# Attention inputs rebuilt: stacked 64-row products, running mean by a scan, a ring of eight banks

**Profile.** The page is one execution under the profiler, slowest core; times in us unless marked ns, Lnnn a source line. Parts: engine busy times, 40 slices in busy tenths (PEclk is TensorE's granted clock), DMA queues, the critical chain, the costliest instruction groups (busy, mean ns, idle before and its releaser), DMA issues. The chain is left out here.

```text
span 437.1 us, 6948 instructions
## 1 busy us (share of the span) xinstructions
PE 358.0 (82%) x2278; PEld 224.8 (51%) x2278; DVE 295.0 (67%) x612; ACT 273.5 (63%) x444; POOL 136.0 (31%) x139
## 2 busy tenths in 40 slices
PE   3970039999999942799999997599999999999992
PEld 1550025858586831577777776454444444434330
DVE  0269867566666866899999982436676566777631
ACT  3696736565656729888888941165666656576670
POOL 0000052353536250566666644303113021110100
PEclk9996559999999965599999999569999999999999
DMA  1060000000000000000000000000001010010011
GB/s 40 28 234 1 0 1 1 0 0 0 0 0 1 1 1 0 1 1 1 2 1 1 1 2 2 0 0 1 13 12 25 1 25 8 17 24 10 16 25 23
DMA packets 8518, 5.73 MB, mean 13 GB/s; under 512 B 8080, under 2 KB 8208, under 8 KB 8360
## 3 DMA queue, kind: packets, MB, share of 16 engines
q1 hardware_dynamic: 8488, 5.34, 4.2%
HBM read 3.30 MB, written 2.04 MB: 12 GB/s over the span
## 5 line engine op out<-in xcount | busy, mean ns | idle before, releaser
L1353 POOL TENSOR_TENSOR cen<-cen,main 125x8 f32<-125x8 f32 x16 | 26.9, 1681 | 56.3 <-DVE cen L1605 29.2
L773 POOL TENSOR_TENSOR rstd<-var,main 125x8 f32<-125x8 f32 x8 | 13.0, 1640 | 85.1 <-DVE var L693 85.1
L962 POOL TENSOR_TENSOR turned<-ua,vb 128x250 f32<-128x250 f32 x32 | 26.1, 815 | 38.7 <-DVE vb L1100 38.7
L1384 ACT ACTIVATE h<-A,main 128x500 f32<-128x500 f32 x56 | 35.2, 671 | 3.1 <-PE A L1424 3.1
L1633 DVE TENSOR_TENSOR zg<-sto,G 128x500 f32<-128x500 f32 x32 | 21.6, 674 | 22.5 <-PE G L1472 14.4
L963 POOL TENSOR_TENSOR turned<-ua,vb 128x250 f32<-128x250 f32 x32 | 30.9, 965 | 0.0
L525 PE MATMUL in<-main,xn 125*128 125x125 f32 x32 | 5.8, 311 | 30.2 <-DVE xn L702 30.2
L1432 PE MATMUL A<-h,main 128*64 128x500 f32 x128 | 30.4, 595 | 0.0
L1528 ACT ACTIVATE sto<-A,main 128x500 f32<-128x500 f32 x32 | 21.4, 673 | 8.4 <-PE A L1432 8.4
L1398 POOL TENSOR_TENSOR key<-gw,key 125x64 f32<-125x64 f32 x8 | 2.6, 321 | 70.1 <-DVE key L1600 70.1
L1099 DVE TENSOR_TENSOR ua<-cs,at_ab 128x500 f32<-128x500 f32 x32 | 21.2, 662 | 3.9 <-ACT cs L984 3.9
(11 more groups left out here) (285 smaller groups left out, 1011.8 us busy)
## 6 DMA issues: line engine op xcount, KB each, us to landing
main<-main_pack SPq DMA_DIRECT2D x1, 2501.5 KB, 9.3
tower_out<-y SPq DMA_DIRECT2D x8, 125.0 KB
tower_out<-y SPq DMA_DIRECT2D x8, 124.0 KB
win<-windows SPq DMA_DIRECT2D x4, 148.4 KB
tok<-tok_pack SPq DMA_DIRECT2D x1, 129.0 KB, 2.1
```

The source lines that it names most:

```text
L962: g(x[:, 0, :], y[:, 0, :], z[:, 0, :], ALU.subtract)
L1353: nc.gpsimd.tensor_tensor(N.rstd[u % 2][:, :], N.var[u % 2][:, :], w("minus_half", HP), ALU.pow)\
L1384: x = nc.scalar.activation(dst[:, :], src, ACT.Relu, bias=bias)
```

**Old kernel.**

- time, median of 3 runs: 441.43 us (438.84 to 443.16)
- profiled execution: time, span: 438.88 us, 437.1 us
- busy over the span: PE, DVE, ACT, POOL: 358.0, 295.0, 273.5, 136.0 us
- one gate product on GpSimd (L794): 1.04 us
- attention inputs, first to last instruction: 55.5 to 158.0 us
- busy in 100 to 120 us: PE, DVE, ACT, POOL: 20.00, 12.67, 11.21, 10.38 us
- granted TensorE clock in 55 to 65 us, 65 to 70, 70 to 155: 0.50, 0.85, 1.00

**Computes.**

```python
def _L0_attn_ref(x, ...):
    pos_cos, pos_sin = (jnp.cos(pp), jnp.sin(pp))
    content = x @ mc_w + mc_b
...
    off_in = jnp.concatenate([x, jnp.broadcast_to(pp[None], (B, L, P))], axis=-1)
    ao = (gelu(off_in @ hop_w1 + hop_b1) @ hop_w2 + hop_b2).reshape(B, L, H, P + 1)
    center = jnp.tanh(ao[..., :P]) * PI
    width = jax.nn.sigmoid(ao[..., -1:]) * 2 + 0.1
    weights = jnp.exp(-0.5 * deltas ** 2 / (width ** 2 + 1e-06))
...
    key_ph = jnp.tanh(x @ cpe_w + cpe_b) * PI
    values = x @ ve_w + ve_b
    gate = jax.nn.sigmoid(gelu(x @ sg_w1 + sg_b1) @ sg_w2 + sg_b2)
    ctx = jnp.cumsum(x @ kce_w + kce_b, axis=1)
    pos = jnp.arange(1, L + 1, dtype=x.dtype).reshape(1, L, 1)
    storage_in = jnp.concatenate([x, ctx / pos], axis=-1)
    st_ph = jnp.tanh(gelu(storage_in @ ksk_w1 + ksk_b1) @ ksk_w2 + ksk_b2) * PI
    gv = values[:, :, None, :] * gate[..., None]
...
```

**Patch.** Each hidden layer's two halves of the 128 partitions are split: for either half p of the rows, one 64-row product with [ksk1 | hop1] (or [hop1 | ksk1]) gives the storage's hidden layer on 64 partitions and the hop's on the other 64, in a bank of its own. Content and value weights stand side by side and are multiplied in 64-row products, the storage product becomes two of 64 x 64, and the width products take 64 rows. The mean is a VectorE scan over the transposed tokens, scaled on GpSimd by 1/(l + 1). The hop's biases and positions, and the storage's bias, are added by VectorE, after which one Gelu per half serves both. The low part of half 0 stays on VectorE, that of half 1 goes to GpSimd, which also adds the layer norm's epsilon. PSUM is a ring of eight banks, each job taking the next one. The steps are unrolled from one list, IN_PLAN, whose second column is how many groups ahead a step runs; every engine executes its steps in the list's order. The diff without the removed lines of the stage, which stand above:

```diff
+    s["hk_add"] = [sb(f"hk_add{p}", [128, LP]) for p in range(2)]
     s["tabA"] = sb("tabA", [128, LP])
     s["pos"] = sb("pos_turns", [128, LP])
...
+        for p in range(2):
+            r = slice(64 * p, 64 * p + 64)
+            ch.tick(nc.vector.tensor_scalar(s["hk_add"][p][r, :], w("pos", 64, first=64 * p), 0.0, s["b_ksk"][r, :],
+                                            ALU.mult, ALU.add))
         ch.tick(nc.vector.tensor_tensor(s["r_out"][:, :], ps0[0:HP, 128:192], w("r_out", HP), ALU.add))
...
@@ -451,7 +450,10 @@
                              scale=-1.0)
         nc.scalar.activation(s["sind"][:, :], rest[0:HP, LP:], ACT.Sin)
         act.wait_ge(setup_products, 1)
-        nc.scalar.activation(s["hop_pos"][:, :], ps1[:, 0:LP], ACT.Identity, bias=w("b_hop1"))
+        for p in range(2):
+            r = slice(64 - 64 * p, 128 - 64 * p)
...
-def attention_inputs(nc, sb, bank, sem, w, s, table, split, hid, cen, key, sto, cont, val, wid, gat):
+IN_PLAN = [
+    ("mean", 4), ("lo0", 0), ("sq", 4), ("hop0", 1), ("scan", 2), ("sto", 0), ("cv", 2), ("root", 3), ("scale", 3),
+    ("key", 2), ("hopc1", 0), ("hop1", 1), ("gelu0", 1), ("wid0", 0), ("hi0", 1), ("cv0", 2), ("gelu1", 1),
+    ("tg", 0), ("var", 4), ("sg", 2), ("hi1", 1), ("cv1", 2), ("cen0", 0), ("cen1", 0), ("lo1", 0), ("key_t", 2),
+    ("wid1", 0), ("turn", 3), ("hk", 2), ("ksk2", 1), ("cms", 2), ("small", 1), ("sg_g", 2), ("hopc0", 1),
+    ("hx", 2), ("xt", 3), ("gat", 0), ("gv", 0),
+]
+IN_RING = 8
+IN_QUADS = NQ - 2
+IN_JOBS = {"turn": ("xt",), "hk": ("hop0", "hop1"), "key": ("key_t",), "sg": ("sg_g",), "cv": ("cv0", "cv1"),
+           "hopc0": ("cen0",), "hopc1": ("cen1",), "ksk2": ("sto",), "small": ("tg", "wid1")}
+IN_LOWS = {"lo0": "vector", "lo1": "gpsimd"}
+IN_WEIGHTS = (("widths", "scalar", ("tg", 6)),
+              ("reciprocals", "vector", ("gat", 6)),
+              ("weights", "scalar", ("cen1", 6)),
+              ("totals", "gpsimd", ("gv", 6)),
+              ("sums", "vector", ("wid1", 7)),
+              ("normalise", "vector", ("gat", 7)))
+
+
...
+        lead = -max(o for _, o in IN_PLAN)
+        order = [(name, at + o) for at in range(lead, NQ) for name, o in IN_PLAN if 0 <= at + o < NQ]
+        place = {step: n for n, step in enumerate(order)}
+        filled = {name: sem("in_filled_" + name) for name in IN_JOBS}
+        emptied = {job: sem("in_emptied_" + job) for jobs in IN_JOBS.values() for job in jobs}
+        bank_of, job_before, at = {}, {}, {}
+        for n, (name, u) in enumerate((name, v + o) for v in range(lead, NQ) for name, o in IN_PLAN if name in IN_JOBS):
+            for job in IN_JOBS[name]:
+                b = len(bank_of) % IN_RING
+                bank_of[job, u] = b
+                job_before[job, u] = at.get(b)
+                if 0 <= u < NQ:
+                    at[b] = (job, u)
+
+        (mean_step, eps_added, xc_ready, sq_ready, var_sum, rstd_ready, xn_ready, xb_ready, hx_done, scan_done, cm_ready,
+         wid_ready, gat_ready, gv_done) = (sem("in_" + n) for n in (
+             "mean_step eps_added xc_ready sq_ready var_sum rstd_ready xn_ready xb_ready hx_done scan_done cm_ready "
...
+        def tensor(pe, name, u):
+            k = u % 2
+            if name not in IN_JOBS:
+                return
+            for job in IN_JOBS[name]:
+                wait_bank(pe, job, u)
+            if name == "turn":
+                pe.wait_ge(xn_ready, u + 1)
+                for t, c in tile_of:
+                    x = nc.tensor.transpose(psum("xt", u)[:, c:c + HP], xn[k][:, t * 128:t * 128 + 128], w("ident", HP, 0, HP))
+            elif name == "hk":
+                pe.wait_ge(emptied["xt"], u + 1)
+                for p in two:
+                    r = slice(64 * p, 64 * p + 64)
+                    mm(psum(f"hop{p}", u)[:, 0:QF], w("hk1", 64, first=64 * p), xt[k][r, :], start=True, stop=False)
+                pe.wait_ge(cm_ready, u + 1)
+                for p in two:
+                    r = slice(64 * p, 64 * p + 64)
+                    x = mm(psum(f"hop{p}", u)[:, 0:QF], s["kskc"][r, :], cm[k][r, :], start=False, stop=True)
+            elif name in ("key", "sg"):
+                pe.wait_ge(emptied["xt"], u + 1)
+                x = mm(psum({"key": "key_t", "sg": "sg_g"}[name], u)[:, 0:QF], w(name + "1"), xt[k][:, :], start=True, stop=True)
+            elif name == "cv":
+                pe.wait_ge(emptied["xt"], u + 1)
+                for t, c in tile_of:
+                    for p in two:
+                        r = slice(64 * p, 64 * p + 64)
+                        x = mm(psum(f"cv{p}", u)[0:HP, t * 128:t * 128 + 128], xt[k][r, c:c + HP], w("mcve", 64, first=64 * p),
+                               start=True, stop=True)
+            elif name == "ksk2":
+                for p in two:
+                    pe.wait_ge(gelu_done[p], u + 1)
+                for p in two:
+                    r = slice(64 * p, 64 * p + 64)
+                    x = mm(psum("sto", u)[r, 0:QF], w("ksk2", 64, a=64 * p, b=64 * p + 64, first=64 * p), hk[k][p][r, :],
+                           start=True, stop=True)
+            elif name[0:4] == "hopc":
+                p = int(name[4])
+                pe.wait_ge(low_done[p], u + 1)
+                if u == 0:
+                    pe.wait_ge(hopc_split, 2)
+                for c in (hopc_high, hopc_low):
+                    x = mm(psum(f"cen{p}", u)[:, 0:QF], c[:, :].bitcast(F32R), hs[k][p][:, :].bitcast(F32R),
+                           start=c is hopc_high, stop=c is hopc_low)
+            elif name == "small":
+                for p in two:
+                    pe.wait_ge(gelu_done[p], u + 1)
+                pe.wait_ge(emptied["sg_g"], u + 1)
+                b0, b1 = psum("tg", u), psum("wid1", u)
+                for t, c in tile_of:
+                    mm(b0[0:HP, 32 + t * 2:34 + t * 2], sh[k][:, c:c + HP], w("sg2"), start=True, stop=True)
+                for t, c in tile_of:
+                    for p, b in enumerate((b0, b1)):
+                        r = hop_rows(p)
+                        x = mm(b[0:HP, t * H:t * H + H], hk[k][p][r, c:c + HP], w("hopw", 64, first=r.start), start=True, stop=True)
+            x.then_inc(filled[name], 1)
+
...
+        def scalar(act, name, u):
+            k = u % 2
+            if name == "sq":
+                act.wait_ge(xc_ready, u + 1)
+                wait(act, var_sum, u - 1)
+                f(sqx[k][:, :], xc[k][:, :], ACT.Square, scale=D ** -0.5).then_inc(sq_ready, 1)
+            elif name == "xt":
+                act.wait_ge(filled["turn"], u + 1)
+                if u >= 2:
+                    reader = last(("hk", "key", "sg", "cv"), u - 2)
+                    act.wait_ge(filled[reader], u - 1)
+                    act.wait_ge(scan_done, 2 * (u - 1))
+                f(xt[k][:, :], psum("xt", u)[:, 0:QF], ACT.Copy).then_inc(emptied["xt"], 1)
+            elif name == "key_t":
+                act.wait_ge(filled["key"], u + 1)
+                f(key[:, u * QF:u * QF + QF], psum("key_t", u)[:, 0:QF], ACT.Tanh, bias=w("b_cpe")).then_inc(emptied["key_t"], 1)
+            elif name == "sg_g":
+                act.wait_ge(filled["sg"], u + 1)
+                wait(act, filled["small"], u - 1)
+                f(sh[k][:, :], psum("sg_g", u)[:, 0:QF], ACT.Gelu, bias=w("b_sg1")).then_inc(emptied["sg_g"], 1)
+            elif name[0:4] == "gelu":
+                p = int(name[4])
+                act.wait_ge(emptied[f"hop{p}"], u + 1)
+                f(hk[k][p][:, :], hk[k][p][:, :], ACT.Gelu).then_inc(gelu_done[p], 1)
+            elif name[0:2] == "hi":
+                p = int(name[2])
+                act.wait_ge(gelu_done[p], u + 1)
+                wait(act, filled[f"hopc{p}"], u - 1)
+                r = hop_rows(p)
+                f(hs[k][p][r, :].bitcast(F32R), hk[k][p][r, :], ACT.Copy).then_inc(high_done[p], 1)
+            elif name[0:3] == "cen":
+                p = int(name[3])
+                act.wait_ge(filled[f"hopc{p}"], u + 1)
+                c = u * 2 * QF + p * QF
+                f(cen[:, c:c + QF], psum(f"cen{p}", u)[:, 0:QF], ACT.Tanh, bias=w("b_hopc")).then_inc(emptied[f"cen{p}"], 1)
+            elif name == "sto":
+                act.wait_ge(filled["ksk2"], u + 1)
+                f(sto[:, u * QF:u * QF + QF], psum("sto", u)[:, 0:QF], ACT.Tanh, bias=w("b_ksk2")).then_inc(emptied["sto"], 1)
+            elif name == "tg":
+                act.wait_ge(filled["small"], u + 1)
+                act.wait_ge(wid_ready, u + 1)
+                wait(act, gat_ready, u - 1)
+                f(tg[k][:, :], psum("tg", u)[0:HP, 32:40], ACT.Tanh, bias=s["b_sg2"][:, :], scale=0.5).then_inc(emptied["tg"], 1)
+
+        def lows(eng, ops, p, u):
+            k, r, o = u % 2, hop_rows(p), other_rows(p)
+            eng.wait_ge(high_done[p], u + 1)
+            ops(hs[k][p][o, :].bitcast(F32R), hk[k][p][r, :], hs[k][p][r, :], ALU.subtract).then_inc(low_done[p], 1)
+
```

(190 more changed lines are left out.)

238 lines of the change are left out of this document (12 added, 226 removed).

**Forecast.** TensorE bounds the stage before, GpSimd after, at about 9 us per group instead of 11.1. Eight groups save 8 x 2.1 = 17 us, less 4 or 5 for filling: about 12, giving 429 us, range 417 to 439.

**Outcome.** The edit saved 1.1% of the run time.

The changed kernel takes 437.83 us (median of 19 runs, 434.22 to 440.31); the kernel before took 443.19 us in as many runs beside it. The ratio is 0.9894, with a 95% interval of 0.9864 to 0.9924: 1.1% faster, some 5 us, where 12 were forecast.

A forecast was written before the change was run, and what follows sets the result against it.

The forecast's parts named there:

- filling the deeper order: Start of the attention-input stage: filling the deeper order of steps costs some 4 us more than before.
- TensorE's work per group: TensorE's work for one group of four sequences falls from 11.1 to about 8.2 us.
- the two 64 x 64 storage products: TensorE, per group: the storage product, a full-height product of 0.84 us, should halve.
- the small products: TensorE, per group: the small width products double in number at half the price, so 1.7 us as before.
- the content and value products: TensorE, per group: the content and value products, 1.84 us, should halve.
- The hidden layers: TensorE, per group: three full-height products become four 64-row ones side by side, 2.5 us becoming about 1.9.
- GpSimd as the bound: GpSimd's some 8.2 us of work per group, with waits near 8.8, set a group's period of about 9 us.
- the term for VectorE: VectorE keeps about 7.5 us per group: scans replace a copy and small steps, one low part leaves.
- The strongest way to a slower time: GpSimd late for low part and mean: TensorE stands twice per step, group over 12 us, about 448 us; slower 0.07.

**Why the prediction was wrong.**

The direction was right and the time (437.8 us) lies in the range of 417 to 439 us, but the gain was forecast at 12 us and was about 5. The main cause is that TensorE's clock fell to half three times, which cost 5.1 us up to the last small product (3.5 of the whole stage); next come 3.7 us more at the stage's end. The stage of the attention inputs, from its first mean to the first product of the next stage, went from 103.15 to 98.24 us. It divides at the end of the last of the small gate and width products on TensorE: 97.97 us after the stage's start before, 89.35 after, and 84.24 in a run that kept the clock up by wider small products. So:

| step | us |
|---|---|
| to the last small product, with the clock kept at 1.00 (the run with wider small products) | -13.7 |
| granted clock falling to half | +5.1 |
| from the last small product to the next stage: 5.2 before, 8.9 after | +3.7 |
| stage | -4.9 |

The first line alone is close to the forecast of 12 (eight groups at 9 us instead of 11.1, less 4 or 5 us for filling the deeper order), but by luck: a group took 9.47 us and not 9, and filling cost nothing more up to there.

- **What failed first: the sum had no term for TensorE's clock.** It took prices from stretches at the full clock and let them hold. In the changed kernel the granted clock fell from 1.00 to 0.50 for 112.6 to 116, 132.6 to 136.6 and from 143.5 us on; before, it held at 1.00 until about 154 us. A run in which the gate and width products moved 64 columns instead of 2 and 4, the added ones unread, kept the clock at 1.00 until the last small product was through, shortened the stage by 3.5 us (98.24 to 94.73) and the last width product's end by 5.1, and measured 432.66 us. This is the largest part of the missing gain that a run shows. Narrow products with GpSimd's additions cut gave falls as well (a mean of 0.66 in 92 to 97 and in 112 to 117 us); wide ones, with those additions cut or with both low parts early on VectorE, gave none before the last groups. Why it falls stays open: the kernel before kept 1.00 with products of 2 and 8 columns. The Trainium skill, "TensorE: Matmul & The Clock Gate", Part 1, says that the throttled state is the default and that activity releases it; the runs agree in so far as more work in the same products kept it up. No idle time shows ahead of the first fall, at 112.6 us: from 92 us on the profile calls TensorE busy throughout.
- **The cost of the deeper order was put at the wrong end.** Filling was forecast to cost 4 us more. In fact the first group's gate came 28.0 us after the start, 30.5 before (there for a pair of groups), and the time to the last small product is eight periods and 8.9 us before, eight periods and 8.5 us with the clock kept up. The end is longer instead, by 3.7 us: before, the window weights of groups 0 to 5, which the next stage needs, were summed from 147.95 us on, while TensorE worked on the last pair; now their sums stand behind the last width product in VectorE's order, and 8.9 us pass from there to the next stage, of which VectorE is busy for 8.0. With the clock kept up it was 10.5 us, which is why only 3.5 of 5.1 us arrived. This is read from the traces; the run that moved the weights forward did not confirm it, since they then delayed the last group, and the stage was 5.5 us longer than without the move (both with the wide small products).
- **TensorE's work per group was forecast at 8.2 us and is about 9.3.** (The steps that the forecast lists come to 7.9, and it does not say what the other 0.3 is.) In the changed kernel it was 9.27 us from one group's hidden layer to the next (118.08 to 127.35 us); with GpSimd's residual additions cut to 8 columns and the clock kept up, a group took 9.38 us while VectorE was busy 85% and GpSimd 77%. The mis-sized terms: the two 64 x 64 storage products, which were to halve 0.84 us, take 0.98, so two of them side by side cost no less than one full product did; the small products, forecast at the 1.7 us they took before, take 1.9; the content and value products, forecast at half of 1.84, take 1.07; the four products of the hop's second layer 1.2 instead of 1.0. The hidden layers were right (1.9 us for four 64-row products in place of 2.5). The Trainium skill, "TensorEngine Tiling (Array Packing)", Key Properties, says that a change of tiling mode drains TensorE. A group here changes its tile shape several times, and the profile shows an idle of 0.74 us on the weight loads ahead of the storage products and of 0.79 ahead of the gate products behind them, against at most 0.36 ahead of the hidden layers and of the content and value products; no run here separates that cost.
- **GpSimd as the bound, 9 us a group, was close in size and not the cause.** The steady period was 9.46 us with VectorE busy 99% and GpSimd 96%, each holding the other up: the gate took 1.17 us instead of 0.16, GpSimd's scaling of the mean 1.50 instead of 1.17 later on. GpSimd was busy for 9.1 us a group, forecast at 8.2; VectorE for 9.4, forecast at 7.5, so the term for VectorE was the more mis-sized. But freeing GpSimd of 2 us a group gained 0.5 us in the stage alone, and 0.1 us a steady group once the clock was kept up, because TensorE's own 9.3 us lie just below.
- **The strongest way to a slower time** was that TensorE would stand for the low part and the mean. It did not in the changed kernel's steady part, where TensorE shows no gap; with both low parts on VectorE, the second in its late place, it did: 448.25 us.

**What to carry to other kernels.**

A change that makes matmuls smaller or fewer must be priced at both levels of TensorE's clock: look in the windows for what TensorE does just before the clock falls, and try there whether wider moving operands, whose extra columns nobody reads, keep it up at little cost (0.1 us a group here). When three engines end within 5% of each other, a saving on one is worth the distance to the second, and where a step stands in an engine's order can cost more than which engine does it: the second low part on VectorE made the stage 10.5 us longer from a late place in its order (with the narrow products, the clock falling too), and no longer from an early one (with the wide products, 93.32 us against 94.73). For a software pipeline, look at the end as well as the beginning: side work that waits for the last group stretches the tail.

**What was not expected of the hardware.**

- The granted clock fell in stretches that the profile shows as 100% busy, with matmuls of 2 and 4 columns ahead; at 64 columns four of them (eight records) took 1.09 us instead of 1.03, and the clock held. The same narrow products ran earlier in the stage with no fall behind them.
- A VectorE operation on 125 x 8 elements took 1.17 us instead of 0.16 while GpSimd added 125 x 512 elements, and xn 1.68 instead of 0.69 beside GpSimd's low part. Operations that read PSUM (0.67) were not lengthened; the low part (0.67) wasn't either, but beside GpSimd it met only work on 8 columns.
- A VectorE scan over 250 columns takes 0.62 us, nearly as much as an addition over 500 (0.68).
